# A perceiver kernel on Trainium2: layer 3's cross-attention loop, six passes of two chunks, becomes one pass of twelve chunks

## The chip, the core and the metric

The kernel runs on one core of one Trainium2 chip. Times are device microseconds (us) of one execution; a kernel's time is the median of several executions. Engines are named as in the profile: PE is the tensor engine (PEld its weight loads), DVE the vector engine, ACT the scalar engine, POOL the general-purpose SIMD engine, SP the engine that issues most DMAs. Each engine runs its own list of instructions and waits for the others by semaphores.

## What is computed

Four layers, each a cross-attention, a self-attention and a feed-forward part, are applied to 128 rows of 256 numbers, with a context of 12,544 rows. The change touches the cross-attention of layer 3 alone. The reference for it:

```python
def _L3_xattn_ref(x, context, Wq, Wk, Wv, Wo):
    H = 16
    DH = 64
    SCALE = DH ** (-0.5)
    q = (x @ Wq).reshape(B, L, H, DH).transpose(0, 2, 1, 3)
    k = (context @ Wk).reshape(B, R, H, DH).transpose(0, 2, 1, 3)
    v = (context @ Wv).reshape(B, R, H, DH).transpose(0, 2, 1, 3)
    scores = jnp.einsum('bhld,bhrd->bhlr', q, k) * SCALE
    attn = jax.nn.softmax(scores, axis=-1)
    out = jnp.einsum('bhlr,bhrd->bhld', attn, v)
    return out.transpose(0, 2, 1, 3).reshape(B, L, INNER) @ Wo
...
x = x + _L3_xattn_ref(_layernorm(x, axis=-1), ctx_1024, L3_xattn_Wq, ...)
```

The softmax runs over all 12,544 context rows, for 16 heads and 128 queries.

## The kernel before

`l3_xattn` calls `wide_attention` (L745) with four groups of four heads. The context is cut into 14 chunks (NCH) of 896 rows, each chunk into 7 tiles (TPC) of 128 rows. One **step** `st` is one chunk for one group of heads, so there are 56 steps, four to a chunk. A step computes its keys (`key`, in four halves, L1211 by way of `products`) and values (`value`, also L1211), the scores (`scores`, L1278 and L1284), the exponentials on ACT (`probs`, L989 and L990), their rest in half precision on DVE (`prob_rest`, L1129), the weighted sums (`sums`, L1297 to L1301), and at its end one addition on DVE to the running sum `l3x_acc` (`gather`, L1137). L1137 runs once per step, so its start times are the clock of this stretch. Keys, values and maxima of step st + 1, and the first two key halves of step st + 2, are made while step st's scores and sums run.

Each engine's order is written by hand in a function `slots` (POOL: `body`): for each of seven tiles the pieces of work that the engine does there. Operands that are too exact for one half-precision number are split in two: ACT writes the upper part of a context chunk (`upper`, L947, four times per chunk, in the chunk's fourth step), POOL the lower part (`lower`). SP loads the next chunk when POOL has done with the last.

The 56 steps are run by a loop on each engine: `BODY` is 8 steps (two chunks), the loop makes `LOOPS - 1` = 6 passes over them, and the last 8 steps stand once behind the loop, with the loads of later chunks left out. I call those last 8 steps the **tail**. PE's loop is at L1341, ACT's at L1018, DVE's at L1170, POOL's at L935:

```python
with pe.Fori(0, LOOPS - 1) as i:
    for st in range(BODY):
        slots(i, st, True, True)
for st in range(BODY):
    slots(LOOPS - 1, st, st + 1 < BODY, st + 2 < BODY)
```

`Fori` is a loop at run time: its body stands once in the engine's instruction list, and at its end a compare-and-branch goes back to the start. The number of the pass, `i`, is in a register. A wait inside the loop is for a count that depends on `i`, and the instruction list has a register addition for most of these counts (`count(i, per_step, extra)`, which is `i * BODY * per_step + extra`). In the tail `i` is a plain number and the counts are constants.

Layers 0 and 1 have a cross-attention of the same manner in another function. There `BODY` is 12 (L171) and the loop, at L731 on PE, makes one pass.

Of the kernel before, what the change touches and what calls it, by code (L numbers as in the profile page):

```python
# [25 lines left out]
DT = D // P  # L26
# [3 lines left out]
TPC = CH // P  # L30
NCH = KEYS // CH
# [122 lines left out]
def narrow_attention(core, name, wq, wk, wv, wo, bq, bk, bv, bo, scale):  # L154
# [15 lines left out]
    per = heads // DT  # L170
    BODY = 12  # L171
    LOOPS = (NCH - 2) // BODY
    VW = 3 * dh + 1
# [40 lines left out]
    with Scope(core, name) as s:  # L214
# [41 lines left out]
        def count(i, per_step, extra):  # L256

            return i * (BODY * per_step) + extra

# [16 lines left out]
        def _(pool):  # L276
# [79 lines left out]
            slots(0, -1, True, True)  # L356
            with pool.Fori(0, LOOPS) as i:
                for st in range(BODY):
                    slots(i, st, True, True)
            for st in range(2):  # L360
                slots(LOOPS, st, st == 0, False)

        @block.scalar
        def _(act):
# [67 lines left out]
            slots(0, -1, True, True, True)  # L432
            with act.Fori(0, LOOPS) as i:
                for st in range(BODY):
                    slots(i, st, True, True, True)
# [4 lines left out]
        def _(dve):  # L440
# [88 lines left out]
            def seen(i, c, k):  # L529

                dve.wait_ge(ctx_in, count(i, 16, 16 * (c + 1)))
                return nc.vector.tensor_reduce(ctx_tops[:, bass.ds(i * (BODY * DT) + (DT * c + k), 1)], ctxb[:, k], AX.X,
                                               ALU.max, apply_absolute_value=True)
# [211 lines left out]
def wide_attention(core, name, groups, wq, wk, wv, wo, scale):  # L745
# [12 lines left out]

    nc = core.nc
    heads, dh = 4, 64  # L760
    BODY = 2 * groups
    STEPS = NCH * groups
    LOOPS = NCH // 2
    VW = 2 * dh + 1
    AW = dh + 1
    ACC, RING0, RINGS = 4, 5, 3
# [25 lines left out]
    with Scope(core, name) as s:  # L792
# [66 lines left out]
        @block.gpsimd  # L859
        def _(pool):  # L860
            chain = Chain(pool, pool_chain)
            pool.sem_inc(ring_free, RINGS)
            pool.sem_inc(phi_ready, RING)
            pool.sem_inc(plo_ready, RING)
            pool.sem_inc(acc_free, 1)
            chain(nc.gpsimd.memset(mcols[:], 0.0))
            chain(nc.gpsimd.memset(acc[:], 0.0))
            chain(nc.gpsimd.memset(maxima[:], LOWEST))

            def lower(i, c, k):  # L870

                pool.wait_ge(hi_ready, i * (4 * DT) + (2 * (DT * c + k) + 2))
                nc.gpsimd.tensor_tensor(clo[:, c % 2, k], ctxb[:, k], chi[:, c % 2, k].bitcast(F32),
                                        ALU.subtract).then_inc(lo_ready, 1)

            def step_max(i, st):

                g, b, par = st % groups, st % 2, st // groups % 2
                at = count(i, 4, 4 * st)
                old, new = maxima[:, par, g, :, 2], maxima[:, 1 - par, g, :, 2]  # L880
                pool.wait_ge(top_ready, count(i, 1, st + 1))
                nc.gpsimd.tensor_tensor(negated[:], shift0[:, g:g + 1].to_broadcast([P, heads]), new,  # L882
                                        ALU.subtract).then_inc(max_step, 1)
                nc.gpsimd.tensor_tensor(fall[:, b], old, new, ALU.subtract).then_inc(fall_ready, 1)
                if st > 0:
                    pool.wait_ge(shift_in_psum, count(i, 2, 2 * st))
                pool.wait_ge(max_step, at + 1)
                nc.gpsimd.tensor_tensor(mcols4[:, :, :, 0], negated4, zero4, ALU.add).then_inc(max_step, 1)
                pool.wait_ge(max_step, at + 2)
                nc.gpsimd.tensor_tensor(rest4, negated4, mcols4[:, :, :, 0], ALU.subtract).then_inc(max_step, 1)  # L890
                pool.wait_ge(max_step, at + 3)
                nc.gpsimd.tensor_tensor(mcols4[:, :, :, 1], rest4, zero4, ALU.add).then_inc(max_step, 1)
                pool.wait_ge(max_step, at + 4)
                nc.gpsimd.tensor_tensor(mcols4[:, :, :, 2], rest4, mcols4[:, :, :, 1],
                                        ALU.subtract).then_inc(columns_ready, 1)
                pool.wait_ge(keep_ready, count(i, 1, st + 1))
                nc.gpsimd.tensor_tensor(acc[:, g], acc[:, g], keep[:, b].to_broadcast([P, heads, AW]),
                                        ALU.mult).then_inc(acc_scaled, 1)

            for k in range(DT):  # L900
                lower(0, 0, k)
            for k in range(DT):
                lower(0, 1, k)
            pool.wait_ge(bounds_ready, 1)
            parts = 0
            for g in (2, 3):
                for m, (hi, lo, w) in enumerate(((wkh, wkl, wk), (wvh, wvl, wv))):
                    scaled = oT[:, 4 * m:4 * m + 4].rearrange("p (k a) n -> p k (a n)", k=DT)
                    for k in range(DT):
                        nc.gpsimd.tensor_tensor(scaled[:, k], w(g, k), inverse[:, m, g:g + 1].to_broadcast([P, D]),  # L910
                                                ALU.mult).then_inc(pool_split, 1)
                    parts += DT
                    pool.wait_ge(pool_split, parts)
                    for k in range(DT):
                        nc.gpsimd.tensor_tensor(hi[:, g, k], scaled[:, k], core.constant("zero"),
                                                ALU.add).then_inc(pool_split, 1)
                    parts += DT
                    pool.wait_ge(pool_split, parts)
                    last = nc.gpsimd.tensor_tensor(lo[:, g], scaled, hi[:, g].bitcast(F32), ALU.subtract)
                    if m == 0:  # L920
                        last.then_inc(pool_split, 1)
                        parts += 1
                last.then_inc(weights_pool, 1)
            pool.wait_ge(q_ready, 1)
            step_max(0, 0)

            def body(i, more):
                for st in range(BODY):
                    if st + 1 < BODY or more:
                        if st % groups == groups - 1 and more:  # L930
                            for k in range(DT):
                                lower(i, st // groups + 2, k)
                        step_max(i, st + 1)

            with pool.Fori(0, LOOPS - 1) as i:  # L935
                body(i, True)
            body(LOOPS - 1, False)

        @block.scalar
        def _(act):  # L940
            def upper(i, c, n, wait):

                k, cols = n // 2, slice((n % 2) * BLK, (n % 2 + 1) * BLK)
                act.wait_ge(ctx_in, i * 32 + 16 * (c + 1))
                if wait:
                    act.wait_ge(v_in_psum, i * (2 * groups * TPC) + groups * TPC * (c - 1))
                nc.scalar.activation(chi[:, c % 2, k, cols], ctxb[:, k, cols], ACT.Copy).then_inc(hi_ready, 1)  # L947

            norm.scalar(act)
# [65 lines left out]
            key(0, 0, 0)  # L1015
            key(0, 0, 1)
            slots(0, -1, True, True, False)
            with act.Fori(0, LOOPS - 1) as i:  # L1018
                for st in range(BODY):
                    slots(i, st, True, True, True)  # L1020
            for st in range(BODY):
                slots(LOOPS - 1, st, st + 1 < BODY, st + 2 < BODY, False)

        @block.vector
        def _(dve):
# [141 lines left out]
            key_rest(0, 0, 0)  # L1167
            key_rest(0, 0, 1)
            slots(0, -1, True, True)
            with dve.Fori(0, LOOPS - 1) as i:  # L1170
                for st in range(BODY):
                    slots(i, st, True, True)
            for st in range(BODY):
                slots(LOOPS - 1, st, st + 1 < BODY, st + 2 < BODY)

            dve.wait_ge(acc_free, STEPS + 1)
            chain(nc.vector.reciprocal(rden[:], acc[:, :, :, dh:AW]))
# [13 lines left out]
        def _(pe):  # L1191
# [34 lines left out]
            def key(i, st, hb):  # L1226

                g, c = st % groups, st // groups
                hf, cols = slice((hb // 2) * P, (hb // 2 + 1) * P), slice((hb % 2) * BLK, (hb % 2 + 1) * BLK)
                at = key_piece(st, hb)  # L1230
                if g == 0 and hb == 0:
                    pe.wait_ge(lo_ready, i * (2 * DT) + DT * (c + 1))
                out = free(i, at)
                pairs = []
                for k in range(DT):
                    pairs += [(wkh[:, g, k, hf], chi[:, c % 2, k, cols]), (wkl[:, g, k, hf], chi[:, c % 2, k, cols]),
                              (wkh[:, g, k, hf], clo[:, c % 2, k, cols])]
                products(out[:, 0:BLK], pairs).then_inc(k_in_psum, 1)
# [99 lines left out]
                             stop=True).then_inc(tops_in_psum, 1)  # L1338
            pe.wait_ge(q_ready, 1)
            slots(0, -1, True, True)  # L1340
            with pe.Fori(0, LOOPS - 1) as i:  # L1341
                for st in range(BODY):
                    slots(i, st, True, True)
            for st in range(BODY):
                slots(LOOPS - 1, st, st + 1 < BODY, st + 2 < BODY)

            for g in range(groups):
                pe.wait_ge(o_ready, g + 1)
# [1669 lines left out]
```

## Time and profile before

| | |
|---|---|
| time, median of 3 runs | 3277.18 us (3274.9 to 3281.01) |
| the profiled execution's own time | 3272.3 us |
| its span, first to last instruction | 3270.4 us |
| mean granted TensorE clock | 0.911 |
| instructions executed | 79974 |
| PE busy | 2761.3 us (84%) |
| DVE busy | 2213.8 us (68%) |
| ACT busy | 1918.8 us (59%) |
| POOL busy | 1215.8 us (37%) |

The profiled execution lasted 3272.3 us, of which 1.9 us lie around the span. How to read the views: a row of the view by line gives a line's instructions, their count, durations in ns and the first and last start, in us from the span's start; PEldq, ACTq and so on are the sequencers, which run register and branch instructions and hand the rest to the engine. In the view of waits a row says who waited for whom, how long in total, how often, and the longest; "issue" means that the profile shows nothing that was waited for. The granted clock is a share of 2.4 GHz: 1.00 is the upper level and 0.5, that is 1.2 GHz, the lower one.

### The profile page before, as it was taken

The numbers are of one execution on the slowest core, as the hardware profiler recorded it, in microseconds if no ns is written. First come the engines' busy times: TensorE is split into PE (matmuls) and PEld (weight loads), VectorE is DVE, ScalarE is ACT, GpSimd is POOL, SyncE is SP. The second block draws the span as 40 slices with busy tenths as digits, with TensorE's granted clock in tenths as the row PEclk, the third lists the DMA queues.
The fourth block names the chain that finished last, engine by engine and source line by source line (L and its number), as shares of the span: only waits on it lengthen the run. The fifth ranks groups of instructions, "written<-read, shape, count | busy, mean of one in ns | idle before, by whom it ended". The sixth has DMA issues, their size and how long they took to land. (4 is left out here: it accounts for less than half of the span.)

```text
span 3270.4 us, 79974 instructions
## 1 busy us (share of the span) xinstructions
PE 2761.3 (84%) x32394; PEld 2153.8 (66%) x32394; DVE 2213.8 (68%) x3880; ACT 1918.8 (59%) x2968; POOL 1215.8 (37%) x1347
## 2 busy tenths in 40 slices
PE   7898889875888898886676753799999999999995
PEld 5677667654677677774234652687878787878874
DVE  6787777744777777773324757577777777777773
ACT  3777677651476777674002731576767676767772
POOL 2776776740467776762012310311111111111110
PEclk7999999985899999997898865899999999999997
DMA  2000000010000000001794530000000000000002
GB/s 111 24 13 24 24 24 13 13 49 12 25 22 24 24 13 24 24 2 54 306 349 135 174 116 23 13 13 14 13 14 13 14 13 14 13 14 13 2 2 84
DMA packets 33144, 153.19 MB, mean 47 GB/s; under 512 B 3328, under 2 KB 3584, under 8 KB 27392
## 3 DMA queue, kind: packets, MB, share of 16 engines
q1 hardware_dynamic: 30720, 141.63, 12.0%
q0 software_dynamic: 2048, 6.29, 0.6%
q8 instruction: 267, 4.37, 0.6%
q14 instruction: 109, 0.89, 0.1%
HBM read 147.78 MB, written 0.13 MB: 45 GB/s over the span
## 5 line engine op out<-in xcount | busy, mean ns | idle before, releaser
L1129 DVE TENSOR_TENSOR l3x_plo<-l3x_p,l3x_phi 128x512 f16<-128x512 f32 x392 | 290.7, 742 | 120.2 <-ACT l3x_phi L990 115.3
L882 POOL TENSOR_TENSOR l3x_negated<-l3x_shift,l3x_maxima 128x4 f32<-128x4 f32 x56 | 33.0, 589 | 714.5 <-DVE l3x_maxima L1115 714.5
L989 ACT ACTIVATE l3x_p<-psum,l3x_unscale 128x512 f32<-128x512 f32 x392 | 269.1, 686 | 42.3 <-PE psum L1284 40.4
L307 POOL TENSOR_TENSOR l0x_plo<-l0x_p,l0x_phi 128x1024 f16<-128x1024 f32 x98 | 222.2, 2267 | 175.7 <-ACT l0x_phi L404 175.7
L307 POOL TENSOR_TENSOR l1x_plo<-l1x_p,l1x_phi 128x1024 f16<-128x1024 f32 x98 | 222.1, 2266 | 173.9 <-ACT l1x_phi L404 173.8
L990 ACT ACTIVATE l3x_phi<-psum,l3x_unscale 128x512 f16<-128x512 f32 x392 | 266.7, 680 | 0.0
L403 ACT ACTIVATE l1x_p<-psum 128x1024 f32<-128x1024 f32 x196 | 201.2, 1027 | 104.7 <-PE psum L661 74.4
L403 ACT ACTIVATE l0x_p<-psum 128x1024 f32<-128x1024 f32 x196 | 201.2, 1027 | 104.5 <-PE psum L661 71.5
L500 DVE TENSOR_REDUCE l1x_maxima<-psum 128x1 f32<-128x448 f32 x448 | 248.6, 618 | 14.0 <-DVE l1x_vrest L489 2.9
L500 DVE TENSOR_REDUCE l0x_maxima<-psum 128x1 f32<-128x448 f32 x448 | 248.6, 618 | 13.8 <-DVE l0x_vrest L489 7.3
L1111 DVE TENSOR_REDUCE l3x_maxima<-psum 128x1 f32<-128x448 f32 x448 | 256.5, 614 | 0.7 <-PE psum L1258 0.5
L1211 PE MATMUL psum<-l3x_wvh,l3x_chi 128*128 128x256 f32 x784 | 246.2, 314 | 3.3 <-DVE l3x_maxima L1111 2.7
L1096 DVE TENSOR_TENSOR l3x_klo<-psum,l3x_khi 128x448 f16<-128x448 f32 x224 | 139.9, 625 | 139.9 <-ACT l3x_khi L964 138.8
L964 ACT ACTIVATE l3x_khi<-psum 128x448 f16<-128x448 f32 x224 | 121.6, 543 | 191.7 <-PE psum L1211 191.6
L971 ACT ACTIVATE l3x_v<-psum 128x256 f16<-128x256 f32 x392 | 152.2, 388 | 123.0 <-PE psum L1211 117.3
L1211 PE MATMUL psum<-l3x_wvh,l3x_clo 128*128 128x256 f32 x784 | 223.0, 284 | 0.0
L1211 PE MATMUL psum<-l3x_wvl,l3x_chi 128*128 128x256 f32 x784 | 223.0, 284 | 0.0
L1297 PEld LDWEIGHTS psum<-l3x_v,l3x_phi 128*128 128x128 f16 x1568 | 141.4, 96 | 109.7 <-issue 54.5
L1297 PE MATMUL psum<-l3x_v,l3x_phi 128*128 128x65 f16 x1568 | 188.1, 195 | 25.2 <-DVE l3x_plo L1129 20.9
L404 ACT ACTIVATE l1x_phi<-psum 128x1024 f16<-128x1024 f32 x196 | 200.7, 1024 | 0.0
L404 ACT ACTIVATE l0x_phi<-psum 128x1024 f16<-128x1024 f32 x196 | 200.7, 1024 | 0.0
L1211 PE MATMUL psum<-l3x_chi,l3x_wkh 128*128 128x448 f32 x448 | 174.7, 390 | 19.6 <-DVE l3x_klo L1096 6.6
(828 smaller groups left out, 9818.5 us busy)
## 6 DMA issues: line engine op xcount, KB each, us to landing
l1f_up<-w_up SPq DMA_DIRECT2D x32, 1024.0 KB, 11.7
l1f_down<-w_down SPq DMA_DIRECT2D x32, 512.0 KB, 10.3
l0x_ctx<-ctxT SPq DMA_DIRECT2D x14, 896.0 KB, 4.6
l1x_ctx<-ctxT SPq DMA_DIRECT2D x14, 896.0 KB, 4.7
l2x_ctx<-ctxT SPq DMA_DIRECT2D x28, 448.0 KB, 4.0
l2x_ctx<-ctx SPq DMA_DIRECT2D x28, 448.0 KB, 3.5
l3x_ctx<-ctxT SPq DMA_DIRECT2D x14, 896.0 KB, 4.6
l3f_w<-mlps SPq DMA_DIRECT2D x3, 2180.0 KB, 8.2
```

The lines of the kernel that those rows point to most:

```text
L307: nc.gpsimd.tensor_tensor(plo[:, at % 2, UW:2 * UW], p32[:, 1], phi[:, at % 2, UW:2 * UW], ALU.subtract).then_inc(plo_pool, 1)
L403: nc.scalar.activation(p32[:, u], src, ACT.Exp)
L404: nc.scalar.activation(phi[:, at % 2, u * UW:(u + 1) * UW], src, ACT.Exp).then_inc(phi_ready, 1)
L500: nc.vector.tensor_reduce(maxima[:, st % 2, h, blk:blk + 1], ps[:, RING0 + at % RINGS, 0:BLK], AX.X, ALU.max).then_inc(ring_free, 1)
L971: nc.scalar.activation(v[:, st % 2, t, :, 0:dh], ps[:, RING0 + at % RINGS, 0:D].rearrange("p (h w) -> p h w", h=heads), ACT.Copy).then_inc ...
L989: nc.scalar.activation(shape(p32[:, at % 2]), src, ACT.Exp, scale=unscale[:, g:g + 1])
L990: nc.scalar.activation(shape(phi[:, at % 2]), src, ACT.Exp, scale=unscale[:, g:g + 1]).then_inc(phi_ready, 1)
L1096: nc.vector.tensor_tensor(klo[:, st % 2, hf, cols], ps[:, RING0 + at % RINGS, 0:BLK], khi[:, st % 2, hf, cols], ALU.subtract).then_inc(rin ...
L1111: nc.vector.tensor_reduce(maxima[:, st // groups % 2, st % groups, n // 2, n % 2:n % 2 + 1], ps[:, RING0 + at % RINGS, 0:BLK], AX.X, ALU.m ...
L1129: nc.vector.tensor_tensor(plo[:, at % 2], p32[:, at % 2], phi[:, at % 2], ALU.subtract).then_inc(plo_ready, 1)
L1211: last = nc.tensor.matmul(out, lhsT, rhs, start=(n == 0), stop=(n == len(pairs) - 1))
L1297: nc.tensor.matmul(out, phi[:, at % 2, cols], v[:, b, t, h, 0:AW], start=(t == 0 and h == 0), stop=True, skip_group_check=True)
```

## The change

`BODY` becomes 12 chunks, 48 steps; the loop makes one pass, and the tail of 8 steps stays as it was, under the name `TAIL`. The counts that depend on `i` are scaled to the longer body.

```diff
-    BODY = 2 * groups
+    CHUNKS = NCH - 2
+    BODY, TAIL = CHUNKS * groups, 2 * groups
     STEPS = NCH * groups
-    LOOPS = NCH // 2
+    LOOPS = (NCH - 2) * groups // BODY
...
-                pool.wait_ge(hi_ready, i * (4 * DT) + (2 * (DT * c + k) + 2))
+                pool.wait_ge(hi_ready, i * (CHUNKS * 2 * DT) + (2 * (DT * c + k) + 2))
...
-                act.wait_ge(ctx_in, i * 32 + 16 * (c + 1))
+                act.wait_ge(ctx_in, i * (CHUNKS * 16) + 16 * (c + 1))
                 if wait:
-                    act.wait_ge(v_in_psum, i * (2 * groups * TPC) + groups * TPC * (c - 1))
+                    act.wait_ge(v_in_psum, i * (CHUNKS * groups * TPC) + groups * TPC * (c - 1))
...
-                    pe.wait_ge(lo_ready, i * (2 * DT) + DT * (c + 1))
+                    pe.wait_ge(lo_ready, i * (CHUNKS * DT) + DT * (c + 1))
...
-            with pe.Fori(0, LOOPS - 1) as i:
+            with pe.Fori(0, LOOPS) as i:
                 for st in range(BODY):
                     slots(i, st, True, True)
-            for st in range(BODY):
-                slots(LOOPS - 1, st, st + 1 < BODY, st + 2 < BODY)
+            for st in range(TAIL):
+                slots(LOOPS, st, st + 1 < TAIL, st + 2 < TAIL)
```

The loops of ACT, DVE and POOL change in the same way as PE's.

PE at the end of the eighth step, before: the weighted sums (L1301), a key half (L1211), and the end of the loop.

```order
L1301 MATMUL psum<-l3x_v,l3x_plo 128x65
L1211 MATMUL psum<-l3x_chi,l3x_wkh 128x448
L1211 MATMUL psum<-l3x_chi,l3x_wkl 128x448
L1211 MATMUL psum<-l3x_clo,l3x_wkh 128x448
L1211 MATMUL psum<-l3x_chi,l3x_wkh 128x448
L1211 MATMUL psum<-l3x_chi,l3x_wkl 128x448
L1211 MATMUL psum<-l3x_clo,l3x_wkh 128x448
L1341 REGISTER_ALU
L1341 COMPARE_AND_BRANCH
L1211 MATMUL psum<-l3x_chi,l3x_wkh 128x448
```

The row behind the branch is the tail's first; in five of the six passes the branch goes back to the body's start, which is the same kind of key half. Now, at the same place (lines stand one lower in the changed kernel):

```order
L1302 MATMUL psum<-l3x_v,l3x_plo 128x65
L1212 MATMUL psum<-l3x_chi,l3x_wkh 128x448
L1212 MATMUL psum<-l3x_chi,l3x_wkl 128x448
L1212 MATMUL psum<-l3x_clo,l3x_wkh 128x448
L1212 MATMUL psum<-l3x_chi,l3x_wkh 128x448
L1212 MATMUL psum<-l3x_chi,l3x_wkl 128x448
L1212 MATMUL psum<-l3x_clo,l3x_wkh 128x448
L1212 MATMUL psum<-l3x_chi,l3x_wkh 128x448
L1212 MATMUL psum<-l3x_chi,l3x_wkl 128x448
L1212 MATMUL psum<-l3x_clo,l3x_wkh 128x448
```

The two key halves follow each other with no branch between them; the branch stands once, behind the 48th step. ACT at the same place before, with the copies of keys (L964), the exponentials of the tail's first tile (L989) and two register additions:

```order
L963 REGISTER_ALU
L964 ACTIVATE l3x_khi<-psum 128x448
L1018 REGISTER_ALU
L1018 COMPARE_AND_BRANCH
L964 ACTIVATE l3x_khi<-psum 128x448
L971 ACTIVATE l3x_v<-psum 128x4x64
L989 ACTIVATE l3x_p<-psum,l3x_unscale 128x512
```

And now:

```order
L991 ACTIVATE l3x_phi<-psum,l3x_unscale 128x512
L965 ACTIVATE l3x_khi<-psum 128x448 x2
L972 ACTIVATE l3x_v<-psum 128x4x64
L990 ACTIVATE l3x_p<-psum,l3x_unscale 128x512
```

The branch and the register additions are gone, here and through all 48 steps: the loop body of PE had 248 register additions per pass, ACT's 102, DVE's 183 and POOL's 50, and the changed body has one on each engine, the loop's own. The work and its order on each engine are the same.

## Rows read from the trace of the kernel before

**Rows 1.** The page, part 1: the span, and PE's busy time.

```profile
span 3270.4 us, 79974 instructions
...
PE 2761.3 (84%) x32394; PEld 2153.8 (66%) x32394; DVE 2213.8 (68%) x3880; ACT 1918.8 (59%) x2968; POOL 1215.8 (37%) x1347
```

**Rows 2.** Windows: the loop, and the tail; stretch, length, busy us by engine, clock, DMA.

```profile
2077.50:3044.00 966.50, 935.42 (x12384) 767.37 (x12383) 730.58 (x1439) 684.48 (x1297) 157.87 (x360) 1.00 0.04 13
3044.00:3197.00 153.00, 146.08 (x1987) 119.99 (x1986) 111.98 (x228) 104.26 (x194) 15.28 (x49) 0.99 0.01 2
```

**Rows 3.** By line, L1137: first and last start in each pass, then in the tail.

```profile
L1137 DVE TENSOR_TENSOR l3x_acc<-l3x_acc,psum x8: 418/418/422, 2097.4 to 2236.5; 128x260 f32<-128x260 f32 x8
...
L1137 DVE TENSOR_TENSOR l3x_acc<-l3x_acc,psum x8: 418/418/422, 2259.9 to 2399.1; 128x260 f32<-128x260 f32 x8
...
L1137 DVE TENSOR_TENSOR l3x_acc<-l3x_acc,psum x8: 418/419/422, 2421.0 to 2560.0; 128x260 f32<-128x260 f32 x8
...
L1137 DVE TENSOR_TENSOR l3x_acc<-l3x_acc,psum x8: 418/419/422, 2583.7 to 2722.7; 128x260 f32<-128x260 f32 x8
...
L1137 DVE TENSOR_TENSOR l3x_acc<-l3x_acc,psum x8: 418/418/420, 2744.8 to 2883.8; 128x260 f32<-128x260 f32 x8
...
L1137 DVE TENSOR_TENSOR l3x_acc<-l3x_acc,psum x8: 418/419/422, 2905.7 to 3044.8; 128x260 f32<-128x260 f32 x8
...
L1137 DVE TENSOR_TENSOR l3x_acc<-l3x_acc,psum x6: 418/418/422, 3064.3 to 3161.6; 128x260 f32<-128x260 f32 x6
```

**Rows 4.** By line, L1341: PE's loop branch; durations are shortest/median/longest.

```profile
L1341 PEldq COMPARE_BRANCH  x6: 83/3744/4012, 2234.6 to 3042.9; - x6
```

**Rows 5.** Waits in the loop, 2077.5 to 3044 us: PE's own.

```profile
PE psum L1297 <- DVE l3x_plo L1129: 17.4, 24, 0.9
...
PE psum L1211 <- DVE l3x_klo L1096: 6.6, 3, 2.2
...
PE psum L1211 <- issue: 4.8, 2, 2.5
```

**Rows 6.** Timeline at the end of the second pass: start us, duration us.

```profile
2398.52 0.37 PE L1211 MATMUL psum<-l3x_clo,l3x_wkh 128*128 128x448 f32 x1
...
2399.50 0.62 DVE L1096 TENSOR_TENSOR l3x_klo<-psum,l3x_khi 128x448 f16<-128x448 f32 x1
...
2401.08 0.47 PE L1211 MATMUL psum<-l3x_chi,l3x_wkh 128*128 128x448 f32 x1 [2.19 <-DVE l3x_klo L1096]
```

**Rows 7.** By line, the same place: the branches of PE and ACT.

```profile
L1341 PEldq COMPARE_BRANCH  x1: 3747/3747/3747, 2397.2 to 2397.2; - x1
...
L1018 ACTq COMPARE_BRANCH  x1: 45/45/45, 2399.0 to 2399.0; - x1
L1018 ACTq FUSED_REGOPS  x1: 50/50/50, 2401.6 to 2401.6; - x1
```

**Rows 8.** Windows behind the first, second and third branch back: the clock.

```profile
2238.40:2243.80 5.40, 5.32 (x42) 4.46 (x43) 1.89 (x4) 1.96 (x4) 0.00 (x0) 0.68 0.02 6
...
2401.00:2406.00 5.00, 4.92 (x48) 4.24 (x49) 2.68 (x5) 2.20 (x4) 0.00 (x0) 1.00 0.03 7
...
2562.20:2567.50 5.30, 5.23 (x41) 4.19 (x42) 1.86 (x4) 2.10 (x4) 0.00 (x0) 0.68 0.02 6
```

**Rows 9.** By line, L970: ACT's register additions ahead of its value copies.

```profile
L970 ACTq ALU_OP  x330: 35/35/35, 2082.4 to 3039.8; - x165
```

**Rows 10.** Layers 0 and 1: PE's one-pass loop L731; PE's longest wait, 64 to 640 us.

```profile
L731 PEldq COMPARE_BRANCH  x2: 74/86/97, 640.3 to 1431.6; - x2
...
PE psum L644 <- POOL l0x_mcols L329: 27.4, 12, 2.3
```

**Rows 11.** The page, part 3: instruction queues; packets, MB, share of 16 engines.

```profile
q8 instruction: 267, 4.37, 0.6%
q14 instruction: 109, 0.89, 0.1%
```

More of the change, by code:

```diff
@@ L925, in _, with body @@
             step_max(0, 0)
-            def body(i, more):
-                for st in range(BODY):
-                    if st + 1 < BODY or more:
+            def body(i, steps, more):
+                for st in range(steps):
+                    if st + 1 < steps or more:
                         if st % groups == groups - 1 and more:
@@ L933, in body @@
                         step_max(i, st + 1)
-            with pool.Fori(0, LOOPS - 1) as i:
-                body(i, True)
-            body(LOOPS - 1, False)
+            with pool.Fori(0, LOOPS) as i:
+                body(i, BODY, True)
+            body(LOOPS, TAIL, False)
         @block.scalar
@@ L1017, in _ @@
             slots(0, -1, True, True, False)
-            with act.Fori(0, LOOPS - 1) as i:
+            with act.Fori(0, LOOPS) as i:
                 for st in range(BODY):
                     slots(i, st, True, True, True)
-            for st in range(BODY):
-                slots(LOOPS - 1, st, st + 1 < BODY, st + 2 < BODY, False)
+            for st in range(TAIL):
+                slots(LOOPS, st, st + 1 < TAIL, st + 2 < TAIL, False)
         @block.vector
@@ L1169, in _ @@
             slots(0, -1, True, True)
-            with dve.Fori(0, LOOPS - 1) as i:
+            with dve.Fori(0, LOOPS) as i:
                 for st in range(BODY):
                     slots(i, st, True, True)
-            for st in range(BODY):
-                slots(LOOPS - 1, st, st + 1 < BODY, st + 2 < BODY)
+            for st in range(TAIL):
+                slots(LOOPS, st, st + 1 < TAIL, st + 2 < TAIL)
             dve.wait_ge(acc_free, STEPS + 1)
@@ L1340, in _ @@
             slots(0, -1, True, True)
-            with pe.Fori(0, LOOPS - 1) as i:
+            with pe.Fori(0, LOOPS) as i:
                 for st in range(BODY):
                     slots(i, st, True, True)
-            for st in range(BODY):
-                slots(LOOPS - 1, st, st + 1 < BODY, st + 2 < BODY)
+            for st in range(TAIL):
+                slots(LOOPS, st, st + 1 < TAIL, st + 2 < TAIL)
             for g in range(groups):
```

## The prediction

> **What bounds the kernel now.** I read the page first. PE is busy for 2761.3 of the 3270.4 us [rows 1], more than any other engine, and the change touches only layer 3's cross-attention, so I went to that stretch. The windows view says that in the loop, 966.5 us long, PE is busy for 935.4 us at granted clock 1.00, the 2.4 GHz level [rows 2]. No other engine comes near: DVE has 730.6 us, ACT 684.5 us. So PE bounds the loop, and what can be won there is PE's idle time, some 31 us, or nothing.
>
> The view of waits puts that idle time down to two kinds of places [rows 5]. One is 17.4 us in 24 waits of the sums (L1297) for DVE's rest of the exponentials, two in each of the 12 chunks. The other is five pauses of a key half (L1211): three of 6.6 us together, put down to DVE, and two of 4.8 us together, put down to "issue", nothing that the profile shows. Five is the number of times that the loop goes back to its start.
>
> The start times of L1137, one per step, show what a pause costs the whole pipeline [rows 3]. Within each of the six passes the first and last start lie 139.0 to 139.2 us apart. From one pass to the next the intervals are 23.4, 21.9, 23.7, 22.1 and 21.9 us. The sixth pass ends without going back, and from it to the tail it is 19.5 us (3044.8 to 3064.3). In the tail, five steps take 97.3 us, 19.46 us each. So an ordinary step takes 19.46 us, and a step with a branch back in it 2.4 to 4.2 us more.
>
> Is it the branch? At the end of the second pass PE's last matmul starts at 2398.52 us and the next at 2401.08 us [rows 6]. PE's branch starts at 2397.2 us and lasts 3747 ns, so until 2400.9 us [rows 7]; the matmuls already handed over cover the first 1.7 us of it, and the rest is the pause of 2.19 us. Over the six passes the branch takes 83 ns at the shortest, the one that is not taken, 3744 ns in the median and 4012 ns at most [rows 4]. The DVE instruction that the wait names, at 2399.50 us for 0.62 us, was over at 2400.12 us, 0.9 us before PE went on; it was not what PE waited for.
>
> **The change part by part.**
>
> *Five branches back go.* PE's idle time in them is 6.6 + 4.8 = 11.4 us [rows 5]. The whole price is the five intervals less five ordinary steps: 23.4 + 21.9 + 23.7 + 22.1 + 21.9 = 113.0 us, less 97.3 us for five steps of the tail, so 15.7 us [rows 3]. The difference of 4.3 us is mostly the clock. Behind the first and the third branch, after pauses of more than 2 us, the granted clock of the next 5.4 and 5.3 us is 0.68 on the mean, and behind the second it is 1.00 [rows 8]. A mean of 0.68 over 5.4 us between levels 1 and 0.5 is 3.4 us at 1.2 GHz, which does 1.7 us less work; twice that is 3.4 us. The 0.9 us left are five restarts of the pipeline, some 0.2 us each. **Gain: 15.7 us.** With the branches gone PE has no pause there, so I take the clock's part with it. If the clock fell at two other places instead, the gain would be 15.7 - 3.4 = 12.3 us. If in other executions it fell behind all five branches, the gain is 15.7 + 3 x 1.7 = 20.8 us. These are the bounds of this term.
>
> *The branches of ACT, DVE and POOL go too.* ACT's branch itself takes 45 ns, at 2399.0 us, but its next sequencer instruction starts at 2401.6 us, 2.5 us later [rows 7]. That lies beside PE's own pause, which ended at 2401.08 us with a key half that ACT needs first, so it costs nothing apart from PE's and none of it is counted again. If PE's pause alone went and ACT's stayed, ACT's copy of the keys would be the next that is late; but all four loops lose their branches.
>
> *The register additions go.* In the loop ACT has, for L970 alone, 330 rows of 35 ns, the last at 3039.8 us: none in the tail [rows 9]. The tail runs the same step with constant counts, and its step is 19.46 us. Inside a pass, seven intervals of 139.1 us hold two ends of chunks and five ordinary steps; taking five tail steps off leaves 41.8 us, 20.9 us for each end of a chunk, and this is so in all six passes. The additions are hidden behind the engines' own work: 0 us. Waits that were carried by an addition now stand as wait instructions of their own, as in the tail: 0 us too. Only the ends of chunks, where ACT copies the next chunk (L947), are not in the tail in their new form. Their extra 1.4 us a step is PE's wait for DVE and ACT [rows 5]. Bounds: if the additions were its cause, at most 17.4 us would go; on the other side, should ACT start eight instructions of such a step later by the 35 ns of one addition each, that is 0.3 us at each of 12 ends, 3.4 us lost. I take 0, since the work that makes the extra 1.4 us, four copies on ACT between the exponentials, stays.
>
> *More instructions are fetched?* The two queues moved 4.37 + 0.89 = 5.26 MB for 79974 instructions [rows 1, 11], 66 bytes each, so a loop's body is fetched again in each pass, and to write it out moves no more. 0 us.
>
> *The single pass that remains.* Its branch is not taken: 83 ns, beside queued matmuls, and 19.5 us for that step, as now. The code behind the loop moves to another place in the list; I bound what that does to the rest of the kernel by one branch's idle time, 2.3 us either way, and take 0.
>
> **The sum.** 3272.3 us, the profiled execution's own time, less 15.7 us is 3256.6 us. That execution is 4.9 us shorter than the median of the runs shown, so for a median I take 3277.2 - 15.7 = **3261.5 us**, 0.48% less.
>
> **The rivals.**
>
> *The pause is not the branch's.* Three of five pauses are put down to DVE's L1096. If that were so they would stay, and the time would be 3277 us. Against it: DVE was done 0.9 us earlier [rows 6], and where the branch is not taken there is no pause [rows 3, 4]. On the price of a branch there is also a figure in print. The Trainium skill (Advanced Engine Details and Errata, Control Flow Timing) gives about 108 ns for a compare-and-branch; by it five branches would be worth an estimated 0.5 us. The trace agrees for the branch that is not taken, with 83 ns, and not for the taken one, with 3744 ns. Chance 0.03, no change.
>
> *Slower: long lists stall while they are fetched.* The 0.89 MB of the smaller queue came in 109 packets, 8.2 kB each, some 124 instructions [rows 11]. The changed bodies of ACT, DVE and POOL hold 1682 + 1490 + 410 = 3582 instructions (counted in the instruction lists), 29 such packets. If at each the engine had to wait as PE does at a branch back (11.4 us in five, 2.3 us), 67 us would be lost, and the time would be 3277 - 16 + 67 = 3328 us. It becomes slower from 15.7 / 29 = 0.54 us a packet on. Against it: ACT's body before already holds 386 instructions, three packets, and its seven intervals in a pass show no such loss [rows 3]; and layers 0 and 1 already run twelve chunks in one pass, with a branch of 74 and 97 ns, where PE's longest kind of wait is for POOL, and "issue" is not among them [rows 10]. Of crossing from one fetched block to the next, the Trainium skill (Runtime: NRT & Kernel Launch, Instruction fetch mechanics) says that it is mostly hidden, and that a taken branch breaks the prefetch; the trace agrees on both. Chance 0.03.
>
> *Faster by more: the ends of chunks lose their wait too.* If the register additions on ACT and DVE are what makes them long, 17.4 us more go: 3244 us. Against it: in those steps ACT has four copies more, and those stay. Chance 0.05.
>
> *The loop is not written out at all.* The instruction lists show that it is: no branch after the eighth step. No chance is left for this.
>
> **How the numbers follow.** The forecast has the remaining 0.89. The range takes the bounds of the gain, 12.3 to 20.8 us, so 3256.4 to 3264.9 us; to the slow side I add 2.3 us for the code behind the loop. That is 3256 to 3267 us; what falls outside is the three rivals, 0.11, and a median that is itself off by more than the runs shown, which lie within 4 us of theirs. A measurement of this kernel can tell 0.2%, 6.6 us, from no change: the forecast with all of its bounds is faster by more than that. Of its 0.89 I give 0.02 to a median too far off to show it; with the 0.05 of the third rival that makes 0.92 faster. Same has 0.03 + 0.02 = 0.05. Slower has 0.03.
>
> **What would show it.** In the profile after: one compare-and-branch of PE's loop instead of six, under 0.1 us; intervals of L1137 of 19.46 us at the places of the five branches; ends of chunks still at 20.9 us; no idle time of L1211 in the view of waits, and L1297's 17.4 us unchanged; clock 1.00 from the loop's start to its end; the loop 951 us long instead of 966.5. Wrong would be: pauses of L1211 without a branch, "issue" time of ACT or DVE spread over the steps, a longer end of chunks, or a clock that falls elsewhere in the loop.

## The result and the profile after

The changed kernel takes 3263.05 us (median of 22 runs) against 3276.18 us (22 runs of the kernel before). The ratio is 0.9965, with a 95% interval of 0.9954 to 0.9977: 11.5 us less, between 7.5 and 15.1 us. The forecast was 3261.5 us, 0.48% less, between 3256 and 3267 us.

The page of the profile after: the span, PE's busy time and the instruction queues (packets, MB, share). These lines answer to [rows 1, 11].

```profile
span 3258.9 us, 76618 instructions
...
PE 2759.8 (85%) x32394; PEld 2151.4 (66%) x32394; DVE 2212.4 (68%) x3880; ACT 1920.8 (59%) x2968; POOL 1221.6 (37%) x1347
...
q8 instruction: 253, 4.15, 0.5%
q14 instruction: 80, 0.66, 0.1%
```

The work is the same, PE's 32394 matmuls among it; 3356 other instructions are gone. The windows view of the loop (length, busy us of PE, PEld, DVE, ACT and POOL, clock, DMA) answers to [rows 2]:

```profile
2077.50:3029.60 952.10, 932.63 (x12388) 766.15 (x12387) 729.71 (x1439) 686.53 (x1298) 162.38 (x360) 1.00 0.04 13
```

By line, the start times of DVE's addition to the running sum (now L1138), and PE's loop branch (now L1342). They answer to [rows 3, 4].

```profile
L1138 DVE TENSOR_TENSOR l3x_acc<-l3x_acc,psum x8: 418/419/422, 2098.6 to 2237.7; 128x260 f32<-128x260 f32 x8
...
L1138 DVE TENSOR_TENSOR l3x_acc<-l3x_acc,psum x8: 419/420/422, 2257.2 to 2396.3; 128x260 f32<-128x260 f32 x8
...
L1138 DVE TENSOR_TENSOR l3x_acc<-l3x_acc,psum x49: 418/419/422, 2098.6 to 3050.0; 128x260 f32<-128x260 f32 x49
...
L1342 PEldq COMPARE_BRANCH  x1: 76/76/76, 3028.7 to 3028.7; - x1
```

Read them as before. The first eight steps still lie 139.1 us apart from first to last. At the place of the first branch the interval is 2257.2 - 2237.7 = 19.5 us, where it was 23.4. From the first start to the 49th, 48 steps take 951.4 us; before it was 3064.3 - 2097.4 = 966.9 us. **The loop gave 15.5 us**, and the sum had 15.7. In the view of waits, PE has one kind of wait left in the loop, against three in [rows 5]:

```profile
PE psum L1298 <- DVE l3x_plo L1130: 17.3, 24, 0.9
```

Where are the other 4 us? The span shrank by 11.5 us. Ahead of the first of these starts lie 2098.6 us instead of 2097.4, and behind the 49th 3258.9 - 3050.0 = 208.9 us instead of 3270.4 - 3064.3 = 206.1. The chain that ended last shows the longer stretch behind: layer 3's feed-forward part loads a chosen expert's weights, and PE multiplies with them. Before (start us, duration us):

```profile
3231.19 8.26 DMA l3f_w<-mlps
...
3239.49 5.28 PE psum L2782 x32
...
3250.16 8.05 DMA l3f_w<-mlps
```

After:

```profile
3217.11 9.22 DMA l3f_w<-mlps
...
3226.38 6.47 PE psum L2783 x32
...
3238.24 8.49 DMA l3f_w<-mlps
```

Two loads take 1.4 us more together, and 32 matmuls behind the first 1.2 us more. Those matmuls do the same work at a lower clock: the granted clock over them is 0.57 on the mean where it was 0.71, and 6.47 x 0.57 = 3.7 us is what 5.28 x 0.71 gives too. None of that is in code that the change touches.

### The profile page after: what moved, and what is told of

The parts are those of the page before. It is cut to its first block and busy times, and to the rows that moved or that the text cites. A ratio compares the mean times of both kernels' runs of the same rounds, so it can differ in the third digit from the quotient of the medians.

```text
span 3258.9 us, 76618 instructions
## 1 busy us (share of the span) xinstructions
PE 2759.8 (85%) x32394; PEld 2151.4 (66%) x32394; DVE 2212.4 (68%) x3880; ACT 1920.8 (59%) x2968; POOL 1221.6 (37%) x1347
## 3 DMA queue, kind: packets, MB, share of 16 engines
q8 instruction: 253, 4.15, 0.5%
## 5 line engine op out<-in xcount | busy, mean ns | idle before, releaser
L1300 PE MATMUL psum<-l3x_v,l3x_phi 128*128 128x64 f16 x1568 | 185.1, 195 | 0.0
## 6 DMA issues: line engine op xcount, KB each, us to landing
l1f_up<-w_up SPq DMA_DIRECT2D x32, 1024.0 KB, 11.5
```

The source lines that it names most:

```text
L1300: nc.tensor.matmul(out[:, 0:dh], phi[:, at % 2, cols], v[:, b, t, h, AW:VW], start=False, stop=True, skip_group_check=True)
```

## Experiments

The measure in all of them is the time of the same 48 steps, from the first to the 49th start of DVE's addition, since it leaves out what varies ahead and behind.

**Two branches back.** All four engines make three passes of four chunks. A table holds the chunks per pass of each engine, and the counts are scaled with it:

```diff
-    LOOPS = NCH // 2
+    CHUNKS = {"pool": 4, "act": 4, "dve": 4, "pe": 4}
+    now = [2]
...
-            return i * (BODY * per_step) + extra
+            return i * (now[0] * groups * per_step) + extra
...
+            now[0] = CHUNKS["pe"]
...
-            with pe.Fori(0, LOOPS - 1) as i:
-                for st in range(BODY):
+            with pe.Fori(0, (NCH - 2) // now[0]) as i:
+                for st in range(now[0] * groups):
```

> Three passes of four chunks on every engine: two branches back instead of five, and the register additions stay in all 48 steps. The measure is the time from the first start of DVE's addition to the running sum to its 49th start, 48 steps: 966.9 us before (2097.4 to 3064.3), 951.4 us in the changed kernel (2098.6 to 3050.0). If the taken branches are the price (forecast): 951.4 + 2 x (2.4 to 4.2) = 956.2 to 959.8 us, with ordinary steps of 19.46 us. If the register additions were the price: 966 to 967 us, spread over the steps. If it is DVE's key rest that PE waits for at the start of a body: the same as for the branches, so this run does not tell those two apart.

By line, in this kernel:

```profile
L1141 DVE TENSOR_TENSOR l3x_acc<-l3x_acc,psum x49: 418/419/422, 2098.0 to 3054.9; 128x260 f32<-128x260 f32 x49
...
L1346 PEldq COMPARE_BRANCH  x3: 83/3421/3652, 2393.6 to 3033.5; - x3
```

The 48 steps take 956.8 us, with two taken branches of 3421 and 3652 ns and one of 83 ns that is not taken. The ratio to before is 0.9970 (0.9951 to 0.9989). The step that holds the first of the two branches takes 21.6 us and that with the second 23.4 us, 2.1 and 3.9 us more than an ordinary one; the clock fell behind the second alone. The register additions are not the price: they stand in all 48 steps here.

**One branch back.** The same table with six chunks for each engine.

> Two passes of six chunks on every engine, one branch back. With the 951.4 us of no branch, the 956.8 us of two and the 966.9 us of five: 951.4 + (2.1 to 4.2) = 953.5 to 955.6 us by the theory that the taken branch is the price, the upper end if the clock falls behind it; the register additions stay in all 48 steps, and by a theory that lets them cost anything it would be 960 us or more.

```profile
L1141 DVE TENSOR_TENSOR l3x_acc<-l3x_acc,psum x49: 416/418/421, 2121.2 to 3075.6; 128x260 f32<-128x260 f32 x49
...
L1346 PEldq COMPARE_BRANCH  x2: 83/2060/4036, 2574.9 to 3054.3; - x2
```

954.4 us, within what was expected, though not at its upper end: the clock fell behind the branch, and the step that holds it took 23.7 us, 4.3 us more than an ordinary one, but the other 47 steps were 1.2 us shorter together than in the changed kernel. So 951.4, 954.4, 956.8 and 966.9 us belong to no, one, two and five branches back: 3.1, 2.7 and 3.1 us each, with the clock's falls in it and a scatter of about 1 us in each total. This kernel ran once, in 3284.62 us, of which 2121.2 us lie ahead of the 48 steps, so its whole time tells nothing.

```diff
-            with pe.Fori(0, LOOPS - 1) as i:
+            with nc.Fori(0, (NCH - 2) // now[0], engines=[pe.engine], hint_back_edge=True) as i:
```

 If the pause is the fetch of the code that the branch goes to (theory): PE's five pauses shrink from 2.2 to 2.5 us to under 0.3 us, the 48 steps take 951.4 + 5 x (0.1 to 0.4) = 952 to 953.5 us, and the kernel is as fast as the changed one, ratio to before 0.995 to 0.997. If the pause is the branch instruction itself or the restart of the engine behind it: 966.9 us, ratio 1.000. If it is PE's wait for DVE: 966.9 us too.

PE's waits in this kernel's loop:

```profile
PE psum L1302 <- DVE l3x_plo L1133: 17.4, 24, 0.9
PE psum L1216 <- issue: 3.5, 5, 1.0
```

The branches at the end of the second pass, PE's first, then ACT's with the sequencer's next two instructions:

```profile
L1346 PEldq COMPARE_BRANCH  x1: 2435/2435/2435, 2399.3 to 2399.3; - x1
...
L1021 ACTq COMPARE_BRANCH  x1: 49/49/49, 2401.1 to 2401.1; - x1
L1021 ACTq BRANCH_PREFETCH_HINT  x1: 31/31/31, 2401.3 to 2401.3; - x1
L1021 ACTq FUSED_REGOPS  x1: 50/50/50, 2401.3 to 2401.3; - x1
```

ACT goes on 0.2 us after its branch; it was 2.5 us [rows 7]. DVE goes on after 0.2 us where it was 2.8 us. PE's five pauses shrink from 11.4 to 3.5 us, and all five are now "issue", none is put down to DVE. The 48 steps take 955.7 us (2102.7 to 3058.3), the ratio is 0.9975 (0.9951 to 0.9999). I had expected 952 to 953.5 us, and pauses under 0.3 us; PE still pauses for up to 1.0 us, and its taken branch takes 1.9 to 2.4 us. The instruction queues on this kernel's page tell more, against [rows 11]:

```profile
q8 instruction: 263, 4.31, 0.5%
q14 instruction: 58, 0.48, 0.0%
```

q8 brings PE's code and q14 that of ACT, DVE and POOL: in the kernels below, with PE alone written out q8 has 253 packets and q14 still 109, and with the other three written out they have 267 and 80. Between 2240 and 3040 us q14 brings 47 packets before and none with the hint: the loop's code of these three engines is not fetched again at all.

PE's is. Before, two packets of 16 KB start on q8 near each branch that is taken, one 0.4 to 1.4 us ahead of its start and one 1.0 to 1.5 us behind it; near the branch that is not taken the second is missing. The branch ends 2.5 to 2.9 us after the second packet's start. With the hint the second is gone, and the branch ends 2.3 to 2.8 us after the start of the first, which lies 0.4 to 0.5 us ahead of the branch. So the fetch of the code that the branch goes to makes all of ACT's and DVE's pauses, and I read what is left of PE's as the same fetch, begun 1.4 to 2.0 us sooner. Why it begins no sooner, though the hint stands at the head of the pass, stays open.

**PE alone written out.** The table with 12 for PE and 2 for the others.

> PE alone makes one pass of twelve chunks; ACT, DVE and POOL keep six passes of two. The forecast said that the pauses of ACT and DVE behind their branches (some 2.5 us) lie beside PE's and cost nothing apart from it, and that they would be late next if PE's alone went. By that: PE runs on, then waits for ACT's copy or DVE's rest of the keys for 0.5 to 1.5 us at each of five places, 48 steps in 954 to 959 us. If only PE's branches cost anything: 951.4 us. If each engine's branch costs its full 2.5 us on the path: 951.4 + 5 x 2.5 = 964 us.

```profile
PE psum L1302 <- DVE l3x_plo L1133: 17.4, 24, 0.9
PE psum L1263 <- DVE l3x_klo L1100: 8.6, 5, 1.8
```

PE has no pause at its key half any more. Instead it waits at L1263, the maxima of scores, for DVE's rest of the keys, five times, up to 1.8 us. The 48 steps take 960.2 us (2131.9 to 3092.1), 1.2 us more than I had thought at most. Of 15.5 us, PE's own branches are worth 6.7 us; the pauses of ACT and DVE, hidden before, take 8.8 us back. ACT's copy of the keys, which the forecast named as late next, does come late, after 2.3 us of "issue" at the end of the second pass, and DVE goes on last, 2.8 us after its branch. The ratio is 0.9990 (0.9956 to 1.0025), which tells nothing by itself.

**PE alone keeps its loop.** The reverse: 2 for PE and 12 for the others.

> The reverse: PE keeps its six passes of two chunks, ACT, DVE and POOL make one pass of twelve. If PE's pause alone sets the price (forecast): nothing is won, 48 steps in 964 to 967 us, depending on how often the clock falls. If the pauses of ACT and DVE add to it: 960 us or less. If PE waited for DVE in the pauses: they shrink, since DVE has no branch any more, and the 48 steps come near 951.4 us.

```profile
PE psum L1302 <- DVE l3x_plo L1133: 17.3, 24, 0.9
PE psum L1216 <- DVE l3x_klo L1100: 6.4, 3, 2.2
PE psum L1216 <- issue: 4.7, 2, 2.4
```

PE's pauses are those of the kernel before, 11.1 us in five, though DVE has no branch left: the row that names DVE as what PE waited for is a wrong lead, as the start times said [rows 6]. The 48 steps take 970.3 us (2102.6 to 3072.9), the ratio is 1.0014 (0.9992 to 1.0036). Nothing is won by ACT, DVE and POOL alone. That it takes 3.4 us more than before was not expected: the clock fell behind three pauses instead of two, and the ends of chunks took 21.0 us instead of 20.9. Why they did is open.

**PE written out, the others with the hint.** PE as in the first of these two; ACT, DVE and POOL keep six passes, with the hint.

> As the kernel in which PE alone is written out, but the loops of ACT, DVE and POOL, still six passes of two chunks, have the hint at the head of each pass. There PE waited 1.6 to 1.8 us for DVE's key rest at each of the five places, 48 steps in 960.2 us. If that wait is ACT's and DVE's fetch of the code that they go back to (theory): it goes, and 48 steps take 951.4 to 952.5 us, with branches and register additions still there on ACT, DVE and POOL. If it is the branches as such, or the additions: 960 us.

```profile
L1141 DVE TENSOR_TENSOR l3x_acc<-l3x_acc,psum x49: 415/418/421, 2093.3 to 3044.0; 128x260 f32<-128x260 f32 x49
```

950.7 us, and PE's only wait in the loop is the 17.3 us at L1302. The wait for DVE is gone with 15 taken branches and all register additions of three engines still there. q14 has 58 packets, as with the hint on all engines. This settles that what ACT and DVE lose behind a branch is the fetch, and that on these three engines a branch or an addition costs nothing on the path by itself. The ratio is 0.9962 (0.9930 to 0.9993), as the change's.

**The changed kernel again.**

> The changed kernel, as it is, once more. The sum gave 15.7 us for the loop, and the first profile shows 15.5 us there; the span shrank by 11.5 us only, with 1.2 us more ahead of the loop and 2.7 us more behind it, where a load from memory took 9.2 instead of 8.3 us. If those 3.9 us are chance (theory): 48 steps again in 951.3 to 951.5 us, and the stretches ahead and behind differ again, by 1 to 3 us in either direction. If they come with the change (the code behind the loop stands elsewhere): the stretch behind the last step is 82 to 83 us again, against 79.9 us before.

```profile
L1138 DVE TENSOR_TENSOR l3x_acc<-l3x_acc,psum x49: 415/419/422, 2095.5 to 3046.5; 128x260 f32<-128x260 f32 x49
```

951.0 us for the 48 steps, 0.3 us under the range that I had given; 2095.5 us ahead of them, 3254.3 - 3046.5 = 207.8 us behind. The ratio is 0.9969 (0.9942 to 0.9995). Ahead, the profiles of all these kernels lie between 2093.3 and 2131.9 us, with no order by kernel; the two longest belong to executions of 3284.62 and 3302.02 us, and the kernel before has some above 3300 us too. I take that part for chance. Behind, they lie between 207.2 us (the hint) and 208.9 us, and only the one profile of before has 206.1 us. With a single profile of it I can't say whether a microsecond comes with the code's new place; the two kernels whose loops are nearest to before's, the hint and PE with its loop, have 207.2 and 207.8 us too, which speaks for chance. So do the parts: over all the profiles the first load takes 8.1 to 9.2 us and the 32 matmuls behind it 5.3 to 6.8 us, and the two profiles compared above hold the shortest of these matmuls (before) and the longest of these loads (after).

**Ends of chunks.** In the changed kernel ACT's copies of the next chunk take 8 of 448 columns; the other 440 are left out, so the keys and values of later chunks are not the context's:

```diff
+                part = slice(cols.start, cols.start + 8) if wait else cols
-                nc.scalar.activation(chi[:, c % 2, k, cols], ctxb[:, k, cols], ACT.Copy).then_inc(hi_ready, 1)
+                nc.scalar.activation(chi[:, c % 2, k, part], ctxb[:, k, part], ACT.Copy).then_inc(hi_ready, 1)
```

> The changed kernel, but ACT's four copies at each end of a chunk (from the third chunk on) take 8 columns instead of 448; the rest of those columns keeps the first chunks' numbers, so the keys and values of later chunks are not the context's. All instructions, waits and semaphores stay. The ends of chunks take 20.86 us against 19.46 us. If ACT's copying is the cause (theory): 19.46 to 19.8 us, 48 steps in 934.6 to 939 us. If it is the waits and instructions, which stay: 20.8 us, 951 us.

ACT's copy, now L949, in the timeline of this kernel (start us, duration us), and then PE's waits in its loop:

```profile
2300.66 0.20 ACT L949 ACTIVATE l3x_chi<-l3x_ctx 128x8 fp32r<-128x8 f32 x1
```

```profile
PE psum L1299 <- DVE l3x_plo L1131: 8.6, 24, 0.5
```

A copy takes 0.20 us instead of 0.57, PE's waits halve, and the 48 steps take 941.2 us (2099.3 to 3040.5). So ACT's copies are the cause, as said, but the price isn't in their columns alone: I had expected 934.6 to 939 us. A copy of 8 columns still stands between the value copy and the exponentials. This kernel ran once, in 3250.31 us.

**Copies with room between them.** The changed kernel, with the four copies in every other slot of the step, and POOL's two subtractions behind its step maximum, since that maximum must not wait for the last copy:

```diff
-                    if st % groups == groups - 1 and loads and t < 2 * DT:
-                        upper(i, st // groups + 2, t, True)
+                    if st % groups == groups - 1 and loads and t % 2 == 0:
+                        upper(i, st // groups + 2, t // 2, True)
...
+                        step_max(i, st + 1)
                         if st % groups == groups - 1 and more:
                             for k in range(DT):
                                 lower(i, st // groups + 2, k)
-                        step_max(i, st + 1)
```

> The changed kernel, with ACT's four copies at the end of a chunk put into every other slot of that step (slots 0, 2, 4, 6 in place of 0, 1, 2, 3), and POOL's two subtractions of that chunk behind its maximum of the next step in place of ahead of it. All work stays. At the ends of chunks PE waits for DVE's rest of the exponentials, 17.3 us in 24 waits, after ACT has run copies in neighbouring slots; with 8 columns a copy that was 8.6 us. If ACT only needs room between the copies to catch up (theory): most of the 17.3 us goes, 48 steps take 935 to 942 us, and the whole is faster than the changed kernel by 9 to 16 us, ratio to before 0.991 to 0.994. If each copy costs PE its own time wherever it stands: 951 us, as the changed kernel.

```profile
L1138 DVE TENSOR_TENSOR l3x_acc<-l3x_acc,psum x49: 412/419/422, 2100.3 to 3038.4; 128x260 f32<-128x260 f32 x49
```

The 48 steps take 938.2 us, and the view of waits lists no wait of PE in the loop. The whole takes 3247.19 us, ratio to before 0.9917 (0.9885 to 0.9948). This is faster than the kernel before. Its interval lies below that of the changed kernel as first measured (0.9954 to 0.9977) and just overlaps the repeat's (0.9942 to 0.9995); in the loop it is the same work in 13.2 us less than the changed kernel. ACT's copies and POOL's subtractions were moved together, so what each is worth isn't shown. The waits at the ends of chunks were worth about as much as the five branches, and were visible in the same view.

## Why the prediction held, and where it did not

*Five branches back are worth 15.7 us.* The loop gave 15.5 us, and kernels with one and two branches lie near the same line. The forecast and the measured gain share one side, the 966.9 us of the only profile of the kernel before, so their agreement shows that the steps with a branch became ordinary ones, and less about other executions. The whole gave 11.5 us by the ratio, 13.1 by the medians, both in the range, and its interval ends at 15.1 us, a little short of the loop's gain. Profiles ahead and behind differ by as much as is missing, and a loop with fewer falls of the clock than in that one profile would be shorter by 1.7 us each; which of the two it was isn't shown.

*The clock goes with the pauses.* In the changed loop the clock is 1.00 from its start to its end. This part of the sum, 3.4 us, came with the rest. That it was two falls belongs to the profiled execution, and is luck as far as the size goes: with PE's loop kept there were three behind five pauses.

*ACT's, DVE's and POOL's branches cost nothing apart from PE's, and would be late next.* Both halves were seen: with PE's loop kept nothing is won, and with PE's alone written out the wait moves to DVE's rest of the keys, 8.6 us in five.

*Register additions and waits as instructions of their own: 0 us.* Ordinary steps stayed at 19.5 us, and with all additions still on three engines the 48 steps take 950.7 us. The rival that gave the ends of chunks to the additions falls with it: PE's wait there stayed at 17.3 us.

*Fetching the written-out code: 0 us.* No idle time of PE is "issue" in the changed loop. The reason that I gave was half right. A loop's body is fetched again in each pass, as the 47 packets show; but to write it out moved less, 4.15 + 0.66 = 4.81 MB instead of 5.26. By 66 bytes an instruction, the 3356 that are gone are an estimated 0.22 MB of the 0.45; I put the rest down to code that was fetched about the branches back and not run. The rival of a slower kernel has no support in any profile.

*The code behind the loop, up to 2.3 us either way.* The one profile has 2.8 us more there, outside the bound; the repeat has 1.7 us. The likelier cause is the scatter of the loads and of the clock behind them, but the bound, one branch's idle time, had nothing to do with either and was too narrow for a single profile.

*The rival that blames DVE's key rest* fell with the kernel in which DVE has no branch and PE pauses as before. *The price of 108 ns per branch*, from the Trainium skill (Advanced Engine Details and Errata, Control Flow Timing), is of the size of a branch whose target is at hand. The trace of before has such loops, in layer 1's feed-forward part; by line, shortest/median/longest:

```profile
L1996 PEldq COMPARE_BRANCH  x7: 83/215/227, 1772.8 to 1827.5; - x7
```

That loop's body holds 24 matmuls, its taken branch takes 215 ns in the median, and no packet starts on q8 while it runs. In the long loop it took 3744 ns [rows 4]. The page Runtime: NRT & Kernel Launch of the Trainium skill (Instruction fetch mechanics) says why: a taken branch whose target is outside the fetched blocks waits for a DMA of it. The run with the hint agrees: named ahead, ACT's 2.5 us shrank to 0.2 us.

## What to carry to other kernels

A branch back to the start of a long loop body can stop the bounding engine while its code is fetched: look for one idle gap per pass, take its price from the start times of an operation that runs once per step, and check the engine that the wait names by its end, since it can be an innocent neighbour. Remove the branch on all engines, since with one engine alone the pause moves to the next. Naming it ahead did as well on ACT, DVE and POOL here (950.7 us with PE written out), but not on PE (955.7 us). Then read the remaining waits of the bounding engine in the same view: here they were worth as much again.

## What was not expected of the hardware

The hint takes away the whole pause of ACT and DVE, and with it their loop's code is not even fetched again (47 packets before, none with it). PE's taken branch still lasts 1.9 to 2.4 us, where a short loop's lasts 0.2 us. The clock does not fall behind each pause: before, it fell behind pauses of 2.17 and 2.46 us and not behind those of 2.19, 2.33 and 2.19 us. An ACT copy of 8 columns takes 0.20 us where one of 448 takes 0.57 us, so it keeps a third of its price.
